# Three more small subtracts on VectorE, three more large ones on TensorE, and the work around them moved

**Trace summary.** The page is one execution under the profiler, slowest core; times in us unless marked ns, Lnnn a source line. Parts: engine busy times, 40 slices in busy tenths (PEclk is TensorE's granted clock), DMA queues, the critical chain, the costliest instruction groups (busy, mean ns, idle before and its releaser), DMA issues.

```text
span 113.5 us, 2311 instructions
## 1 busy us (share of the span) xinstructions
PE 88.3 (78%) x918; PEld 42.6 (38%) x918; DVE 88.6 (78%) x126; ACT 54.8 (48%) x90; POOL 85.9 (76%) x77
## 2 busy tenths in 40 slices
PE   2697979999999079699795499758189949938980
PEld 1196957667776033143221122213021314312250
DVE  5121596995959895565999999999999959799941
ACT  4101554565556653336728580697391391430930
POOL 6400799999999999999999969999992059880400
PEclk9999999999999955899999679999976999999999
DMA  3999000000000499300009832004995000897043
GB/s 50 387 304 370 17 6 0 6 0 6 3 6 0 84 167 236 107 0 0 0 5 223 247 114 98 0 0 92 251 249 182 0 0 0 225 286 263 0 165 118
DMA packets 5722, 12.11 MB, mean 107 GB/s; under 512 B 816, under 2 KB 1616, under 8 KB 5584
## 3 DMA queue, kind: packets, MB, share of 16 engines
q1 hardware_dynamic: 4976, 10.47, 32.6%
q10 hardware_dynamic: 736, 1.49, 4.1%
HBM read 3.18 MB, written 2.10 MB: 47 GB/s over the span
## 4 chain that ended last, share of the span: by engine, by line
DVE 24%; POOL 23%; PE 23%; ACT 9%; DMA 7%; issue 7%; ACTq 3%; SPq 1%; DVEq 0%; POOLq 0%
POOL u L222 22%; PE acc L734 9%; PE acc L784 6%; DVE m L620 6%; DVE slots L609 6%; ACT slots L522 4%; DMA early<-in_first_dram 4%; DMA early<-att 3%; DVE att L634 3%; PE acc L697 2%; PE slots L784 2%; ACTq L561 2%; PE slots L697 2%; DVE att L626 2%; DVE early L673 2%
## 5 line engine op out<-in xcount | busy, mean ns | idle before, releaser
L222 POOL TENSOR_TENSOR u<-cen 128x1056 f32<-128x1056 f32 (+9 forms) x44 | 70.6, 1651 | 7.9 <-DVE u L222 7.9
L522 ACT ACTIVATE slots<-u 128x1024 f32<-128x1024 f32 (+2 forms) x48 | 35.2, 744 | 30.7 <-POOL u L222 16.4
L609 DVE TENSOR_TENSOR slots<-slots,u 128x1024 f32<-128x1024 f32 (+2 forms) x36 | 30.8, 871 | 8.7 <-ACT slots L522 8.5
L784 PE MATMUL acc<-early,wc 128*32 128x512 f32 x168 | 22.1, 675 | 8.0 <-DMA early<-att 8.0
L713 PE MATMUL acc<-early 128*32 128x256 f32 (+1 forms) x512 | 24.8, 353 | 1.4 <-DVE cen L598 0.7
L620 DVE TENSOR_TENSOR m<-slots,m 128x1024 f32<-128x1024 f32 (+2 forms) x30 | 25.8, 860 | 0.1
L713 PEld LDWEIGHTS acc<-early 128*32 128x32 f32 x512 | 18.3, 110 | 7.7 <-issue 1.3
L784 PEld LDWEIGHTS acc<-early,wc 128*32 128x32 f32 x168 | 5.4, 120 | 24.3 <-issue 14.3
L689 PE MATMUL acc<-eye 128*128 128x512 f32 x22 | 11.4, 652 | 3.8 <-POOL eye L437 2.2
L755 PE MATMUL slots<-m,eye 128*128 128x512 f32 x24 | 11.8, 614 | 3.1 <-ACT m L537 3.1
L606 DVE TENSOR_TENSOR m<-slots,u 128x1024 f32<-128x1024 f32 (+2 forms) x12 | 10.3, 862 | 2.8 <-ACT slots L522 2.7
(11 more groups left out here) (39 smaller groups left out, 56.1 us busy)
## 6 DMA issues: line engine op xcount, KB each, us to landing
early<-att SPq DMA_DIRECT2D x24, 204.0 KB, 3.6
early<-in_x_dram SPq DMA_DIRECT2D x1, 1024.0 KB, 5.7
out_dram<-early SPq DMA_DIRECT2D x2, 512.0 KB, 5.3
early<-eye SPq DMA_DIRECT2D x1, 816.0 KB, 6.9
early<-att ACTq DMA_DIRECT2D x4, 204.0 KB, 5.0
early<-in_g_weight_dram SPq DMA_DIRECT2D x1, 768.0 KB, 7.4
out_dram<-early SPq DMA_DIRECT2D x3, 256.0 KB, 2.6
early<-in_first_dram ACTq DMA_DIRECT2D x2, 320.0 KB, 5.0
```

The lines of the kernel that those rows point to most:

```text
L222: return eng.tensor_tensor(u[j][:, r0 - base:r1 - base, g], cen[:, PAD + r0:PAD + r1, g, left:left + wide], cen[:, PAD + r0 - dy:PAD + r1 ...
L522: nc.scalar.activation(slot_px(j, t), ahead(j, t), ACT.Copy).then_inc(u_copied, 1)
L609: nc.vector.tensor_tensor(slot_px(j, t), slot_px(j, t), here(j, t), ALU.mult).then_inc(multiplied, 1)
L784: last = nc.tensor.matmul(at[C * q:C * (q + 1)], weights[:, i, :], src[:, y0:y0 + r1 - r0, :, i:i + W], start=i == 0, stop=i == TAPS - 1)
```

**Old kernel.**

| | us |
|---|---|
| median of 3 runs (113.99 to 115.18) | 115.16 |
| the profiled execution | 115.35 |
| its span, first to last instruction | 113.5 |
| busy: TensorE / VectorE / GpSimd / ScalarE | 88.3 / 88.6 / 85.9 / 54.8 |

**Reference program.**

```python
# layer 0: 8 x 8 patches; mix channels and patch positions with a 512 x 512 matrix
xf = x patches as (n, 32 * 16, 8, 8)
cen = unpatch(einsum('oi,nikj->nokj', g_weight, xf)) + x

# layer 1: differences to neighbours at distance s = 1 and 3, in 4 directions
for s in (1, 3):
    prod_d = (cen - cen shifted by +d*s) * (cen - cen shifted by -d*s)   # d: 4 directions
    m_s = min over d of prod_d
att = max(m_1, m_3) + mean(m_1, m_3)
g = conv1x1(pw_weight, depthwise3x3(dw_weight, att))
out = cen * sigmoid(g) + cen
```

**Change tried.**

- Subtracts (0,2), (1,2), (1,4) go from GpSimd to VectorE; (4,1), (5,1), (5,5) from GpSimd to TensorE with a move on ScalarE. The new differences 2 (4,1), 3 (5,1) and 4 (5,5) stand in TensorE's order before strip 1 (difference 2) and before strip 3 (3 and 4), and their moves behind ScalarE's copies (3,6) and (4,4); the strip waits for them. The second bank of difference 2 waits for gate 0, differences 3 and 4 for gate 1.
- Gate 0 goes from behind (3,6) to behind (3,4). Moves of pieces 2, 3, 4 and 6 go one place. GpSimd's third result goes behind its last subtract.
- TensorE starts on 512 zeroed columns of `eye` without waiting for the identity; two warm multiplies in place of one there, none in place of two before strip 1, one in place of three before strip 3. `eye` is 640 columns wide instead of 896.
- The copies of the last window are split by strip: strip 7 waits for its own eight parts only, strip 8 for the other twelve; VectorE has four and five of them, ScalarE three and four, GpSimd one and three.

```diff
-    DVE_SUBTRACTS = [(0, 0), (0, 4)]
-    PE_SUBTRACTS = [(3, 5), (4, 5)]
-    MOVE_AFTER = {(0, 1): 2, (0, 3): 3, (1, 1): 4, (1, 3): 5, (1, 7): 6, (2, 0): 7, (2, 2): 8, (2, 4): 9}
-    DIFFERENCE_AFTER = {(2, 6): 0, (2, 7): 1}
-    GATE_AFTER = {(3, 6): 0, (4, 1): 1, (4, 7): 2}
+    DVE_SUBTRACTS = [(0, 0), (0, 2), (0, 4), (1, 2), (1, 4)]
+    PE_SUBTRACTS = [(3, 5), (4, 5), (4, 1), (5, 1), (5, 5)]
+    MOVE_AFTER = {(0, 2): 2, (0, 4): 3, (1, 0): 4, (1, 3): 5, (1, 6): 6, (2, 0): 7, (2, 2): 8, (2, 4): 9}
+    DIFFERENCES_AFTER = {(2, 6): [0], (2, 7): [1], (3, 6): [2], (4, 4): [3, 4]}
+    DIFFERENCES_BEFORE_STRIP = {1: [2], 3: [3, 4]}
+    GATE_AFTER = {(3, 4): 0, (4, 1): 1, (4, 7): 2}
-    RESULT_AFTER = [(4, 1), (4, 6), (5, 4)]
+    RESULT_AFTER = [(4, 1), (4, 6), (5, NP - 1)]
-    WARM_BEFORE_X = 1
+    WARM_BEFORE_X = 2
-    WARM_BEFORE_STRIP = {1: 2, 3: 3, 5: 5}
+    WARM_BEFORE_STRIP = {3: 1, 5: 5}
...
+        def difference_px(i):
+            t, j = PE_SUBTRACTS[i]
+            r0, r1 = u_new(j, t)
+            at = BANK * (i % 2) if r1 - r0 <= SR else 0
+            return acc[:, at:at + (r1 - r0) * G * W]
...
+        EARLY_PARTS = [(q, dy, *rows) for q in range(QUADS) for dy, rows in enumerate(((0, 2), (0, 1), (3, 4)))]
+        PARTS_OF = {LAST: [(q, 2, 0, 2) for q in range(QUADS)] + [(q, 1, 1, 2) for q in range(QUADS)],
+                    LAST + 1: [(q, dy, 2, 4) for dy in range(2) for q in range(QUADS)]
+                              + [(q, 2, 2, 3) for q in range(QUADS)]}
+        DVE_PARTS, ACT_PARTS, POOL_PARTS = ({LAST: PARTS_OF[LAST][a:b], LAST + 1: PARTS_OF[LAST + 1][c:d]}
+                                            for a, b, c, d in ((0, 4, 0, 5), (4, 7, 5, 9), (7, 8, 9, 12)))
...
-            nc.gpsimd.memset(eye[:], 0.0).then_inc(eye_zeroed, 1)
-            pool.wait_ge(eye_zeroed, 1)
-            mid = eye[:, (WP - 1) * P:WP * P]
+            nc.gpsimd.memset(eye[:, 0:BANK], 0.0).then_inc(eye_zeroed, 1)
+            mid = eye[:, BANK:BANK + P]
+            nc.gpsimd.memset(mid, 0.0).then_inc(eye_zeroed, 1)
+            pool.wait_ge(eye_zeroed, 2)
...
-            pe.wait_ge(eye_ready, 1)
+            pe.wait_ge(eye_zeroed, 1)
...
                 if i == 0:
                     pe.wait_ge(minus_ready, 1)
+                elif i <= 2:
+                    pe.wait_ge(u_moved, i)
                 else:
-                    pe.wait_ge(u_moved, i)
+                    pe.wait_ge(gate_ready, 2)
                 for b, r in enumerate(range(r0, r1, SR)):
+                    if i == 2 and b == 1:
+                        pe.wait_ge(gate_ready, 1)
...
+                for i in DIFFERENCES_BEFORE_STRIP.get(s, []):
+                    difference(i)
+                if s in DIFFERENCES_BEFORE_STRIP:
+                    pe.wait_ge(u_moved, DIFFERENCES_BEFORE_STRIP[s][-1] + 1)
                 warm(WARM_BEFORE_STRIP.get(s, 0), at)
...
                 if s >= LAST:
-                    pe.wait_ge(part_copied, EARLY_PARTS + len(POOL_LAST))
-                    pe.wait_ge(last_window_dve, 1)
-                    pe.wait_ge(last_window_act, 1)
+                    pe.wait_ge(part_copied, len(EARLY_PARTS) + sum(
+                        len(POOL_PARTS[strip]) for strip in range(LAST, s + 1)))
+                    pe.wait_ge(last_window_dve, s - LAST + 1)
+                    pe.wait_ge(last_window_act, s - LAST + 1)
```

More of the change, by code:

```diff
@@ L360, in result, with last_part @@
             return eng.tensor_tensor(staged(i), staged(i), cen_rows(i), ALU.mult)
[L364 to L369, removed]
-            first = SR * LAST + dy
[L371 to L376, removed]
+        EARLY_PARTS = [(q, dy, *rows) for q in range(QUADS) for dy, rows in enumerate(((0, 2), (0, 1), (3, 4)))]
[4 more added lines that the diff above has]
+                                            for a, b, c, d in ((0, 4, 0, 5), (4, 7, 5, 9), (7, 8, 9, 12)))
+        def last_part(q, dy, a, b):
+            first = SR * LAST + dy
+            return (window[2][C * dy:C * (dy + 1), q, G * AW * a:G * AW * b],
+                    att[C * q:C * (q + 1), first + a:first + b].rearrange("p y g x -> p (y g x)"))
         def window_source(s, q):
@@ L382, in window_source @@
                            ap=[list(first.ap[0]), [G * AW, TAPS], list(first.ap[1])])
-        ACT_PARTS = [part for parts in ACT_WINDOWS.values() for part in parts]
+        ACT_ISSUES = [part for parts in ACT_WINDOWS.values() for part in parts]
         block = ctx.enter_context(nc.Block())
@@ L420, in _ @@
                 for q in range(QUADS):
-                    if (s, q) not in ACT_PARTS:
+                    if (s, q) not in ACT_ISSUES:
                         sp.dma_start(window[s % 2][0:TAPS * C, q], window_source(s, q)
@@ L479, in _ @@
             pool.wait_ge(gated_pool, POOL_UNITS)
[L480 to L486, removed]
-            pool.wait_ge(att_ready, n_att(T - 1))
[L488 to L492, removed]
+            for n, part in enumerate(EARLY_PARTS):
+                if n:
+                    pool.wait_ge(part_copied, n)
+                nc.gpsimd.tensor_copy(*last_part(*part)).then_inc(part_copied, 1)
+            pool.wait_ge(att_ready, n_att(T - 1))
+            for n, part in enumerate(POOL_PARTS[LAST] + POOL_PARTS[LAST + 1]):
+                pool.wait_ge(part_copied, len(EARLY_PARTS) + n)
+                nc.gpsimd.tensor_copy(*last_part(*part)).then_inc(part_copied, 1)
         @block.scalar
@@ L564, in _ @@
                         move_mixed(MOVE_AFTER[t, j])
-                    if (t, j) in DIFFERENCE_AFTER:
-                        move_difference(DIFFERENCE_AFTER[t, j])
+                    for i in DIFFERENCES_AFTER.get((t, j), []):
+                        move_difference(i)
                     if (t, j) in GATE_AFTER:
@@ L570, in _ @@
             act.wait_ge(stored[1], 16)
-            for n in ACT_LAST:
-                for dst, src in last_part(n):
-                    last = nc.scalar.activation(dst, src, ACT.Copy)
-            last.then_inc(last_window_act, 1)
+            for strip in (LAST, LAST + 1):
+                for part in ACT_PARTS[strip]:
+                    last = nc.scalar.activation(*last_part(*part), ACT.Copy)
+                last.then_inc(last_window_act, 1)
             for i in range(len(GATE_AFTER), len(UNITS)):
@@ L667, in _ @@
                 nc.vector.tensor_tensor(att_px(t), slot_px(NP - 1, t), packed(m3, t), ALU.min).then_inc(att_ready, 1)
-            for n in DVE_LAST:
-                if n == DVE_LAST[0]:
-                    dve.wait_ge(att_ready, n_att(T - 1))
-                    dve.wait_ge(stored[1], 16)
-                for dst, src in last_part(n):
-                    last = nc.vector.tensor_copy(dst, src)
-            last.then_inc(last_window_dve, 1)
+            dve.wait_ge(att_ready, n_att(T - 1))
+            dve.wait_ge(stored[1], 16)
+            for strip in (LAST, LAST + 1):
+                for part in DVE_PARTS[strip]:
+                    last = nc.vector.tensor_copy(*last_part(*part))
+                last.then_inc(last_window_dve, 1)
             for i in range(POOL_UNITS, len(UNITS)):
@@ L691, in _ @@
             warm(WARM_BEFORE_X, acc[:, 0:BANK])
-            ident = eye[:, (WP - 1) * P:WP * P]
+            ident = eye[:, BANK:BANK + P]
+            pe.wait_ge(eye_ready, 1)
             for k in range(WP):
```

20 lines of the change are left out of this document (11 added, 9 removed).

**Outcome.** Run time went down by 4.5%.

| | before | changed |
|---|---|---|
| median, us | 114.93 | 110.39 |
| lowest to highest | 113.99 to 115.18 | 108.66 to 112.94 |
| the profiled execution | 115.35 | 108.66 |
| its span | 113.5 | 106.9 |
| busy: TensorE / VectorE / GpSimd / ScalarE | 88.3 / 88.6 / 85.9 / 54.8 | 85.9 / 91.7 / 79.7 / 56.4 |

The ratio is 0.955, with an interval of 0.944 to 0.967: 4.5% faster. The forecast was 109.7 in a range of 107.8 to 112.6. The executions of either kernel lie several us apart: the profile of the changed kernel is of its shortest execution, whose page prints the full clock throughout, that of before of one with three stretches at the lower level, so the two profiles differ by more (6.6) than the medians (4.5).

What follows compares the result with a forecast made beforehand. GpSimd was taken to bound up to about 54 us, VectorE after. 4.4 - 0.2 + 1.2 + 0.1 = 5.5 off the profiled 115.35 gives 109.85, less 0.19 for the median: 109.7, range 107.8 to 112.6.

Steps and rivals of the forecast that it cites:

- GpSimd sets the pace to 54, VectorE from there: Whole span: GpSimd bounds up to about 54 us, VectorE after it, so GpSimd's savings count up to 54 only.
- The contention: Step 1: two VectorE subtracts slow GpSimd beside them by 0.45 and 0.55, together 1.0 us, bounds 0 and 1.3.
- The start: First mixing: earlier warming shortens it by 1.3 us, bounds 0 and 1.4; little arrives, since GpSimd's addition waits for g_weight.
- Difference 0: TensorE's step 3, plane 5: starts at 37.9, takes about 3.9 at full clock; the term is 4.4 us gained.
- the open fork: TensorE's clock behind an idle 1.6 to 2.3 us holds or partly falls, costing 0 to 1.5 us; 0.5 taken.
- Step 3: Strip 1 waits for difference 2's move; the delay is hidden by 0.4, or costs up to 0.8; 0.2 us taken.
- Rival 4: TensorE at lower clock from difference 2's second bank to step 3's maxima: 4.1 us slower, 119.3; chance 0.04.
- Step 4: Strips 3 and 4 take 5.6 instead of 7.05, so gate 2 ends earlier: gain 1.2 us, bounds 0 and 1.4.
- The end: Last window split so strip 7 waits for less; strip 6 ends just before it, so gain 0.1 us only.

Runs made afterwards that it cites:

- the second trace of the changed kernel: The changed kernel run again with nothing altered, on a chip where the kernel before had 114.63: median 110.31 us, ratio 0.961.
- the first four runs: Changed kernel with (0,2), (1,2), (1,4) back on GpSimd: 111.91; same plus three idle multiplies: 110.54; kernel before plus those: 111.94; changed kernel with old start: 110.80.

**Why the prediction was right, step by step.**

- **GpSimd sets the pace to 54, VectorE from there.** Right. All that was taken off GpSimd behind step 3 was worth nothing, and 5.74 of the 6.6 us between the two profiles is there when step 3 begins, and 3.77 of 4.8 with the second trace of the changed kernel.
- **The contention.** The price for GpSimd was put at 1.0 for the two of step 1; the pair's rows give 2.1 and 1.2 arrived, so 0.9. Right in size: 0.4 of it falls in step 1, and 0.5 on the first row of step 2, which the prediction did not have there. So step 2 began at 23.91, not at 25.1. (By the prediction's own terms it should have been 2.7 earlier, not 2.6.) That VectorE pays as well, 0.56 and 0.62 for the two and up to 0.8 for (0,4), was not in the sum; its idle time in step 2 covered it, as it covered the subtracts themselves.
- **The start.** For the first subtract 1.3 earlier was expected; the profile shows 1.38, the other traces 0.8 to 1.9 against the same trace of before, whose 12.06 is the latest of three with the old start. That a wait for g_weight takes a part of it back holds in the other traces, not in the changed kernel's first one, where step 1 began at 17.52 and not at 17.95; in the six other traces with the same step 0 it was 17.76 to 18.91, five of them within 0.3 of the forecast, which so had the usual case.
- **Difference 0.** Forecast at 37.9; 37.18 in the first trace, 37.86 in the second. Its clock was the open fork, priced 0 to 1.5 with 0.5 taken: 0 in the first trace, 1.3 in the second. Forecast for step 3's first multiply 49.2 to 49.7; 48.33 and 50.30. The first is 0.9 before this range: difference 0 was 0.7 ahead, without the wait for g_weight. The second is 0.6 behind it, since the clock cost 1.3 where 0.5 had been taken.
- **Step 3.** Strip 1 waits for the move of difference 2, and VectorE does not notice. Right: no wait at 70.44. Rival 4, the slow side, needed the clock to stay low for far longer than it did in any trace. Its sum has the 0.2 of this step twice: 3.9 slower, not 4.1.
- **Step 4: this term was mis-sized.** It was put at 1.2, on the reasoning that strips 3 and 4 would take 5.6 in one piece once the clock held. The clock held, but strip 4 waited 1.19 for its window, since the transfers of windows 3 and 4 fill the engines until about 81; the pair still took from 76.93 to 83.68, 6.75 instead of 7.05. 0.36 arrived. In the kernel before the low clock had hidden that wait, so no row showed it there.
- **The end.** Put at 0.1, it was 0.45: strip 7 no longer waits for the copies, and it can be issued ahead of the modelled end of strip 6, which the sum had taken for a bound.
- **Sum.** The terms were 4.4, -0.2, 1.2 and 0.1; in the two traces of the changed kernel they were 5.7 and 3.8, 0, 0.4, 0.5. The medians lie 4.5 apart, less than either pair of traces (6.6 and 4.8), since the traced execution of before, 115.35, was longer than the others beside it. That the forecast is within 0.7 of the measured median is in part luck: step 4 was put 0.7 to 0.8 too high, the clock's price was a guess between two ends that both occurred, and the end was put 0.4 too low.

**What to carry to other kernels.**

When a wait is taken away, ask what stood hidden under the slow work behind it: the strips' low clock covered a late transfer, and the clock's return was worth 0.36 of the 1.2 that it had been priced at. An engine's idle time in front of a serial piece on the critical chain can be priced twice, once as the wait and once as the clock at which the piece then runs; with one idle multiply in the hole the median was 0.8 us lower, between sets that were measured apart. A subtract moved from GpSimd to VectorE is no clean trade where GpSimd goes on subtracting beside it: of the pair's 2.1 us 1.2 arrived, some 60%.

**What the runs showed of the hardware.**

- VectorE's subtract and GpSimd's beside it, each with two inputs in SBUF, slow each other, and the second to start pays. VectorE's 396 elements of step 1 took 0.57 us alone and 0.92 to 1.66 when they started beside a running GpSimd subtract, and ended 0.42 to 0.44 after it in all nine traces; 560 elements took 0.73 alone and 0.87 to 1.87. GpSimd's 1056 elements took 3.01 instead of 2.51, its addition of 128 elements 0.98 and 1.04 instead of 0.45, each with a VectorE subtract already under way.
- VectorE's products and maxima, with one input in PSUM, did not pay: 1024 elements took 1.21 to 1.23 us with GpSimd subtracting all the time beside them and with GpSimd idle, in the kernel before and in the changed one.
- TensorE's granted clock fell or held behind idle times of 2.0 to 2.8 us, execution by execution: it fell behind 2.01, 2.06 and 2.11 and held behind 2.38, 2.47 and 2.80. Stretches at the lower level lasted 3 to 7 us.
- Executions of one kernel lay up to 4.6 us apart (kernel before: 111.06 to 115.69 over all chips). On the chip of the first four runs the longer ones had the lower mean granted clock; on another 111.22 stood at 0.967 and 114.68 to 115.16 at 0.970. So the clock is a part of it. The start is another: step 1 began at 17.52 to 18.91 with the same step 0. The rest has no cause here.
- The page's granted clock prints full speed from the start, yet the first multiplies run at half speed; 16 records of the first mixing started 0.85 us apart in the kernel before and 0.44 later on. With 3.8 us of idle work ahead, the mixing at line 700 was at 0.83 for the first 16 records, 0.58 for the next, and 0.44 from there.
